# Turning x on the vector engine instead of the tensor engine in a fused graph attention kernel

**Profile.** How to read it: one execution, slowest core, us unless ns; L and a number is a source line. 1 busy time by engine, 2 the same in 40 slices (tenths; PEclk the granted TensorE clock), 3 DMA queues, 4 the chain that set the end, 5 groups by cost and what they waited for, 6 DMA issues and landing times.

```text
span 1195.9 us, 20439 instructions
## 1 busy us (share of the span) xinstructions
PE 1178.8 (99%) x6329; PEld 1010.0 (84%) x6329; DVE 895.8 (75%) x1785; ACT 462.5 (39%) x770; POOL 483.3 (40%) x1016
## 2 busy tenths in 40 slices
PE   9999999999999999999999999999999999999995
PEld 8888888888888888888888888888888888888884
DVE  5567877777877777877777877777877777787777
ACT  4333334343334344334344234344334344334342
POOL 0134344444344444335444335434335434434432
PEclk9999999999999999999999999999999999999998
DMA  6111223221223221223231223221222231222111
GB/s 213 36 63 45 80 79 97 88 85 55 79 79 97 88 93 48 79 79 97 88 97 53 70 79 97 88 97 53 70 82 93 88 97 60 70 84 86 53 62 70
DMA packets 57326, 96.14 MB, mean 80 GB/s; under 512 B 14432, under 2 KB 14560, under 8 KB 57312
## 3 DMA queue, kind: packets, MB, share of 16 engines
q1 hardware_dynamic: 57312, 95.96, 24.8%
HBM read 62.19 MB, written 33.74 MB: 80 GB/s over the span
## 4 chain that ended last, share of the span: by engine, by line
PE 97%; DVE 2%; issue 1%; POOL 0%; ACT 0%; DVEq 0%; POOLq 0%
PE ring L294 44%; PE ring L320 10%; PE ring L322 10%; PE ring L321 9%; PE gram_ps L333 5%; PE gram_ps L334 5%; PE gram_ps L335 5%; PE xt_ps L301 5%; PE turn_ps L361 2%; PE ring L391 1%; PE gram_ps L294 0%; PE turn_ps L383 0%; DVE v_lo L645 0%; PE turn_ps L294 0%; DVE stats L842 0%
## 5 line engine op out<-in xcount | busy, mean ns | idle before, releaser
L645 DVE TENSOR_TENSOR t_lo<-ring,t_hi 128x512 fp32r<-128x512 f32 x256 | 173.3, 689 | 150.9 <-ACT t_hi L522 149.5
L294 PE MATMUL ring<-xt_hi,u_hi 128*128 128x512 f32 x640 | 249.4, 390 | 0.1
L294 PE MATMUL ring<-xt_hi,u_lo 128*128 128x512 f32 x640 | 249.1, 389 | 0.0
L294 PE MATMUL ring<-xt_lo,u_hi 128*128 128x512 f32 x640 | 249.0, 389 | 0.0
L522 ACT ACTIVATE t_hi<-ring 128x512 fp32r<-128x512 f32 x256 | 153.4, 599 | 183.5 <-PE ring L294 175.9
L320 PE MATMUL ring<-wvo_hi,xt_hi 128*128 128x512 f32 x512 | 211.5, 413 | 0.0
L522 ACT ACTIVATE v_hi<-ring 128x512 fp32r<-128x512 f32 x128 | 76.7, 599 | 326.2 <-PE ring L322 326.2
L322 PE MATMUL ring<-wvo_hi,xt_lo 128*128 128x512 f32 x512 | 200.6, 392 | 0.0
L321 PE MATMUL ring<-wvo_lo,xt_hi 128*128 128x512 f32 x512 | 199.4, 390 | 0.0
L333 PE MATMUL gram_ps<-t_hi,xt_hi 128*128 128x256 f32 x512 | 147.3, 288 | 0.1
L335 PE MATMUL gram_ps<-t_hi,xt_lo 128*128 128x256 f32 x512 | 144.7, 283 | 0.0
(11 more groups left out here) (142 smaller groups left out, 2076.2 us busy)
## 6 DMA issues: line engine op xcount, KB each, us to landing
x_nodes<-in_x SPq DMA_DIRECT2D x128, 256.0 KB, 2.8
out_y<-y_nodes SPq DMA_DIRECT2D x64, 256.0 KB, 2.0
out_y<-wo_raw SPq DMA_DIRECT2D x64, 256.0 KB, 2.0
wl_raw<-coef_dram SPq DMA_DIRECT2D x31, 512.0 KB, 3.5
wg_raw<-scale_dram SPq DMA_DIRECT2D x31, 256.0 KB, 3.7
wl_raw<-in_L_gnn_W_lang SPq DMA_DIRECT2D x4, 256.0 KB, 3.6
wg_raw<-in_L_gnn_W_grav SPq DMA_DIRECT2D x1, 1024.0 KB, 8.0
wo_raw<-in_L_gnn_W_O SPq DMA_DIRECT2D x1, 1024.0 KB, 10.1
```

Of the source, the lines that this page charges most:

```text
L294: last = nc.tensor.matmul(out, lhsT, rhs, start=(n == 0), stop=(n == len(pairs) - 1))
L645: return nc.vector.tensor_tensor(out, whole, hi.bitcast(F32), ALU.subtract)
```

**Timings so far.**

- median of 3 runs: 1197.97 us (1197.61 to 1199.49)
- the profiled execution: 1198.31 us, span 1195.9 us
- TensorE busy (matmul): 1178.8 us, 99%
- VectorE busy: 895.8 us, 75%
- GpSimd busy: 483.3 us, 40%
- ScalarE busy: 462.5 us, 39%
- chain that ended last: PE 97%, DVE 2%, issue 1%
- share of `xt_ps` (L301) in that chain: 5%
- DMA: 96.14 MB, mean 80 GB/s; queue 1 24.8% of 16 engines

**Task.**

```python
z_l = einsum('bnd,ed->bne', x, W_lang); z_g = einsum('bnd,ed->bne', x, W_grav)
v = einsum('bnd,ed->bne', x, W_V)
zn = z_l / maximum(norm(z_l, axis=-1, keepdims=True), EPS)
A_l = maximum(einsum('bnd,bmd->bnm', zn, zn), 0.0) * not_eye
sq = sum(z_g * z_g, axis=-1, keepdims=True)
d2 = maximum(sq + swapaxes(sq, -1, -2) - 2.0 * einsum('bnd,bmd->bnm', z_g, z_g), 0.0)
A_g = exp(-d2 / (2.0 * sigma * sigma)) * not_eye
K = w_l * row_stochastic(A_l * adj) + (1.0 - w_l) * row_stochastic(A_g * adj)
out = layernorm(x + einsum('bnd,ed->bne', einsum('bnm,bmd->bnd', K, v), W_O))
```

**Change tried.** x is loaded as 32x32 blocks (`x_blocks`), and one VectorE instruction for each graph transposes these blocks into `xt_whole`, a tile in SBUF with features on partitions. This takes place two rounds ahead of the round's own grams, after the projections t = 1 to 4. ScalarE makes `xt_hi` in the same places, GpSimd makes `xt_lo`, which VectorE made before. The order of features differs from that of a full transpose, and the setup splits the weights in the same order. GpSimd no longer copies x: a second load brings x straight into the tile of the residual. K is summed, and its `hi` part made, after projection t = 5; the grams have one more stage of waits.

```diff
+TURN_AFTER = {1: (0,), 2: (1,), 3: (2,), 4: (3,)}
+SUM_AFTER = 5
...
-        x_nodes = [sb(f"x_nodes{i}", [P, GB, D]) for i in range(2)]
+        x_blocks = sb("x_blocks", [P, GB, J, C, Q])
+        xt_whole = sb("xt_whole", [P, C, GB, N])
...
@@ sync
-            for b in range(GB):
-                sp.dma_start(x_nodes[0][:, b], x[b]).then_inc(x_loaded[0][b], 16)
+            x_rows = x.rearrange("(i r b) (j k) d -> i r k (b j) d", r=2, b=GB, k=Q)
+            x_pairs = x.rearrange("(i r b) n d -> i r n b d", r=2, b=GB)
+            def load_blocks(rows):
+                for q in range(J):
+                    sp.dma_start(x_blocks[q * Q:(q + 1) * Q].rearrange("p b j c i -> p (b j) (c i)"),
+                                 rows[:, :, q * P:(q + 1) * P]).then_inc(blocks_loaded, 16)
...
-            def transfers(g, parity, y_before=None, x_after=None):
+            def transfers(g, parity, y_before=None, x_again=None, x_after=None):
                 if x_after is not None:
+                    sp.wait_ge(x_turned, GB * (g + 2))
+                    load_blocks(x_after)
+                if x_again is not None:
                     for b in range(GB):
-                        sp.wait_ge(x_copied, GB * g + b + 1)
-                        sp.dma_start(x_nodes[parity][:, b], x_after[b]).then_inc(x_loaded[parity][b], 16)
+                        sp.wait_ge(y_stored[b], 16 * (g - 1))
+                    sp.dma_start(y_nodes[parity], x_again).then_inc(y_loaded[parity], 16)
                 if g is not LAST:
                     scale_to_rows(g)
                     coef_to_rows(g)
                 if y_before is not None:
                     store(g - 1, 1 - parity, y_before)
@@ tensor
-            def turn_x(g, parity, b):
-                pe.wait_ge(x_loaded[parity][b], x_loads(g, parity))
-                for c in range(C):
-                    last = nc.tensor.transpose(xt_ps[:, c], x_nodes[parity][:, b, c * P:(c + 1) * P], ident[:])
-                last.then_inc(xt_made, 1)
             def grams(g, parity):
-                early, late = GRAM_ORDER[:-1], GRAM_ORDER[-1:]
+                early, middle, late = GRAM_ORDER[:-2], GRAM_ORDER[-2:-1], GRAM_ORDER[-1:]
+                pe.wait_ge(t_hi_made, NT * (g + 1) - 2)
+                pe.wait_ge(t_lo_made, NT * (g + 1) - 2)
+                gram(g, parity, 0, early)
+                gram(g, parity, 2, early)
                 pe.wait_ge(t_hi_made, NT * (g + 1) - 1)
                 pe.wait_ge(t_lo_made, NT * (g + 1) - 1)
-                gram(g, parity, 0, early)
-                gram(g, parity, 2, early)
+                gram(g, parity, 0, middle)
+                gram(g, parity, 2, middle)
                 pe.wait_ge(t_hi_made, NT * (g + 1))
                 pe.wait_ge(t_lo_made, NT * (g + 1))
                 gram(g, parity, 0, late)
...
             def iteration(g, parity, first=False, last=False):
-                if not last:
-                    pe.wait_ge(xt_lo_made, GB * (g + 1))
-                    turn_x(g + 1, 1 - parity, 0)
...
                 for b in range(GB):
-                    if not last and b:
-                        pe.wait_ge(xt_lo_made, GB * (g + 1) + b)
-                        turn_x(g + 1, 1 - parity, b)
@@ scalar
             def split_x(g, parity, b):
-                act.wait_ge(xt_made, GB * g + b + 1)
-                hi_of(xt_hi[parity][:, :, b], xt_ps[:]).then_inc(xt_hi_made, 1)
+                act.wait_ge(x_turned, GB * g + b + 1)
+                hi_of(xt_hi[parity][:, :, b], xt_whole[:, :, b]).then_inc(xt_hi_made, 1)
...
+                    act.wait_ge(v_made, GB * (g + 1))
                     for t in range(NT):
                         split_t(g + 1, t)
                         if t in NORMALISE_AFTER and not first:
                             for b in NORMALISE_AFTER[t]:
                                 normalise(g - 1, 1 - parity, b)
+                        if t in TURN_AFTER and turns:
+                            for b in TURN_AFTER[t]:
+                                split_x(g + 2, parity, b)
+                        if t == SUM_AFTER:
+                            split_k(g)
@@ vector
-            def split_x(g, parity, b):
-                dve.wait_ge(xt_hi_made, GB * g + b + 1)
-                lo_of(xt_lo[parity][:, :, b], xt_ps[:], xt_hi[parity][:, :, b]).then_inc(xt_lo_made, 1)
+            def turn_x(g, b, first=False):
+                dve.wait_ge(blocks_loaded, 16 * J * (g + 1))
+                if not first:
+                    dve.wait_ge(xt_hi_made, GB * (g - 1) + b + 1)
+                    dve.wait_ge(xt_lo_made, GB * (g - 1) + b + 1)
+                nc.vector.transpose(xt_whole[:, :, b].rearrange("p c (j k) -> p j c k", k=Q), x_blocks[:, b])\
+                    .then_inc(x_turned, 1)
...
                 for t in range(NT):
                     split_t(g + 1, t)
-                    if t == 1:
+                    if t == 0:
                         edges_gt(g)
-                sum_k(g)
+                    if t in TURN_AFTER and turns:
+                        for b in TURN_AFTER[t]:
+                            turn_x(g + 2, b)
+                    if t == SUM_AFTER:
+                        sum_k(g)
@@ gpsimd
-            def copy_x(g, parity, to_stored=True):
+            def split_x(g, parity):
                 for b in range(GB):
-                    pool.wait_ge(xt_made, GB * g + b + 1)
-                    if to_stored:
-                        pool.wait_ge(y_stored[b], 16 * (g - 1))
-                    nc.gpsimd.tensor_tensor(y_nodes[parity][:, b], x_nodes[parity][:, b],
-                                            row_scale[:, 1, 0:1].broadcast_to([P, D]), ALU.mult).then_inc(x_copied, 1)
+                    pool.wait_ge(xt_hi_made, GB * g + b + 1)
+                    nc.gpsimd.tensor_tensor(xt_lo[parity][:, :, b], xt_whole[:, :, b], xt_hi[parity][:, :, b].bitcast(F32),
+                                            ALU.subtract).then_inc(xt_lo_made, 1)
...
                     scale_edges(g)
+                    if turns:
+                        pool.wait_ge(v_made, GB * (g + 1))
+                        split_x(g + 2, parity)
```

More of the change, by code:

```diff
@@ L49 @@
 NEWTON = 3
+Q = 32
+J = N // Q
 WARM_UP = 16
@@ L93, in attention_layernorm @@
         v_lo = sb("v_lo", [P, GB, D], F32R)
-        p_diag = sb("p_diag", [P, GB, A, N])
         p_l = sb("p_l", [P, GB, N])
         q_g = sb("q_g", [P, GB, N])
-        s_l = sb("s_l", [P, GB, N])
-        m_l = sb("m_l", [P, GB, N])
         d_g = sb("d_g", [P, GB, N])
@@ L133, in attention_layernorm @@
         y_nodes = [sb("y_nodes", [P, GB, D])[:], wo_raw[:]]
+        in_wv = wv_raw[:].rearrange("p c d -> p (c d)")
+        p_diag = in_wv[:, :A * GB * N].rearrange("p (b a n) -> p b a n", a=A, b=GB)
+        s_l, m_l = (in_wv[:, (A + i) * GB * N:(A + i + 1) * GB * N].rearrange("p (b n) -> p b n", b=GB) for i in range(2))
         in_wl = wl_raw[:].rearrange("p c d -> p (c d)")
@@ L158, in attention_layernorm @@
         ring = [psum(f"ring{i}", [P, D]) for i in range(RING)]
-        xt_ps = psum("xt_ps", [P, C, N])
+        turn_s_ps = psum("turn_s_ps", [P, GB, N])
         gram_ps = psum("gram_ps", [P, GB, A, N])
@@ L181, in attention_layernorm @@
         wvo_made, wvo_hi_made, wvo_lo_made = sem("wvo_made"), sem("wvo_hi_made"), sem("wvo_lo_made")
-        x_loaded = [[sem(f"x_loaded{i}_{b}") for b in range(GB)] for i in range(2)]
+        blocks_loaded = sem("blocks_loaded")
+        y_loaded = [sem(f"y_loaded{i}") for i in range(2)]
         y_stored = [sem(f"y_stored{b}") for b in range(GB)]
-        xt_made, t_made, v_made, o_made = sem("xt_made"), sem("t_made"), sem("v_made"), sem("o_made")
+        x_turned, t_made, v_made, o_made = sem("x_turned"), sem("t_made"), sem("v_made"), sem("o_made")
         gram_made, turned = sem("gram_made"), sem("turned")
@@ L191, in attention_layernorm @@
         v_hi_made, v_lo_made = sem("v_hi_made"), sem("v_lo_made")
-        x_copied, resid_made = sem("x_copied"), sem("resid_made")
+        resid_made = sem("resid_made")
         pl_copied, diag_masked, diag_made, q_made = sem("pl_copied"), sem("diag_masked"), sem("diag_made"), sem("q_made")
@@ L210, in by_rows, with by_feature, by_chunk, y_loads @@
             return w.rearrange("(c p) d -> p c d", p=P)
-        def x_loads(g, parity):
+        def by_feature(w):
+            return w.rearrange("p (q c i) -> p c q i", c=C, i=Q)
+        def by_chunk(w):
+            return w.rearrange("p (c q i) -> p c q i", c=C, i=Q)
+        def y_loads(g, parity):
             return 16 + (g - parity) * 8
@@ L225, in _ @@
             sp.dma_start(wg_raw[:], by_rows(w_grav)).then_inc(wg_loaded, 16)
-            for b in range(GB):
-                sp.dma_start(x_nodes[0][:, b], x[b]).then_inc(x_loaded[0][b], 16)
+            x_rows = x.rearrange("(i r b) (j k) d -> i r k (b j) d", r=2, b=GB, k=Q)
+            x_pairs = x.rearrange("(i r b) n d -> i r n b d", r=2, b=GB)
```

(85 more changed lines are left out.)

**Predicted.** The prediction took TensorE, busy 99% of the span, to bound the kernel. 1198 us less 56 us for the turns gave a floor of 1142 us; 6 us of delay made 1148 us, range 1140 to 1168.

**After the run.** Change in run time: +10.2%.

| | before | changed |
|---|---|---|
| median | 1198.19 us | 1324.15 us (1314.76 to 1340.25, 4 runs) |
| ratio to before | | 1.102, 95% interval 1.096 to 1.109 |
| span of the profiled execution | 1195.9 us | 1313.0 us |
| one round | 35.72 us | 39.2 us in most, 40 to 40.5 in four, 41 us in six |

The change made the kernel 126 us slower, where 50 us faster had been forecast.

What follows compares the result with a forecast made beforehand.

Steps and rivals of the forecast that it cites:

- The saving on TensorE: On TensorE, 128 turns of x removed at 0.44 us each: about 56 us gained whole, a floor of 1142 us.
- The exchange of work: VectorE swaps 128 subtractions of 685 ns for transposes, GpSimd copies for subtractions, at about the same time.
- the delay in the projections: In the projections, added work delays the last t_lo: 0.2 us in each of 32 rounds, 6 us in all.
- The way to a slower kernel that the prediction named: Transposes of 1.3 us, late GpSimd: sum of K stops VectorE over 1.8 us a round, 1205 us; slower: 0.05.

**Why the prediction was wrong.**

**What the chip did.** The changed kernel took 1324.15 us instead of 1198.19, because ScalarE splits each block of x right behind its transpose. ScalarE's next `t_hi` stands in its stream behind that split; the split waits for VectorE's transpose; the transpose stands in VectorE's stream behind `t_lo`; and `t_lo` waits for the `t_hi` before. Four times in a round the two engines take turns in this way, 2.49 us each time, and a fifth time, 2.72 us, with the sum and split of K. Neither has more than about 1.3 us of work in such a step (ScalarE 1.8 us where a normalisation stands in it). TensorE's projections were finished 3.3 us before the operands of the grams were there. With ScalarE's split of x and of K each moved behind the next `t_hi`, and nothing else changed, the kernel took 1159.93 us: these two places in one engine's order cost 164 us.

**The saving on TensorE: right.** The prediction put one turn of x at 0.44 us from the distance of two starts, and 128 of them at 56 us, a floor of 1142 us. With both splits moved, the last full round, in which TensorE neither turns x nor waits for `t_lo`, took 33.93 us, against 35.72 us for a round before: 1.79 us for four turns, 0.45 us each. The floor was real; the waits cost more than the turns had.

**The exchange of work: right for VectorE, too low for GpSimd, and it decided nothing.** The prediction put transposes and GpSimd's subtractions at the time of what they replace. A transpose takes 700 ns, the subtraction that it replaces 685 ns. GpSimd's subtractions take 1292 ns (1510 ns with both splits moved), the copies before took 1060 to 1062. The kernel with both splits moved has all of this, and the second load of x, and is 39 us faster than the kernel before.

**The step that failed: the delay in the projections.** The prediction added up what the new work would push back ("a turn and a split of K ahead of t = 6 and t = 7 push that t_lo to 622.0 to 622.6") and put the loss at 0.2 us in each round. It took both engines' work in the stretch as two sums that run side by side. What it left out is who waits for whom: both streams run in order, so a wait in one holds up everything behind it, and the new instructions closed a ring through both. The diff shows it in two loops: `split_t; turn_x` on VectorE and `split_t; split_x` on ScalarE, in the same t. The durations known then, 0.60 us for `t_lo` and for a transpose and two ScalarE splits of 0.6 us, give about 2.4 us for one time round. The trace of before has these lines for the first two `t_lo` and `edges_gt` (L793), and for the last projection:

```profile
610.86 1.28 DVE L645 TENSOR_TENSOR t_lo<-ring,t_hi 128x512 fp32r<-128x512 f32 x2
612.06 0.68 DVE L793 SCALAR_TENSOR_TENSOR wl_raw<-e_g,mask_t 128x512 f32<-128x512 f32 x1
```
```profile
619.94 0.39 PE L294 MATMUL ring<-xt_hi,u_lo 128*128 128x512 f32 x1
```

The second `t_lo`, put behind `edges_gt` as in the diff, would start at 612.06, or at 610.3 with three subtractions of 0.6 us gone ahead of it. Four times round, the sixth `t_lo` ends at about 620.5, and with the K step and the last two `t_lo` the eighth at about 624.1; the last stage of the grams wants it at 621.1 (projections over at 618.9, three turns earlier than before, and 18 matmuls of 0.12 us). That is an estimate of 3.0 us late in each round against 1.8 us saved, near 1240 us: still too little, but on the right side, and from rows of the profile before. The changed kernel shows about 5.2 us (a round of 39.2 us, where 33.93 us are without a wait): VectorE reached the second `t_lo` about 1.2 us later in the round than worked out here, and the steps took 2.49 and 2.72 us.

**The way to a slower kernel that the prediction named was the wrong one.** It had the sum of K stop VectorE because GpSimd's scaled edges come late, for 1205 us. In the changed kernel GpSimd's scaled edges end at 632.10 (628.96 and 3.14 us), and the sum of K starts at 636.65: the ring had made VectorE so late that GpSimd was no longer in question. With only ScalarE's split of K moved later the kernel took 1285.67 us, with only its split of x 1189.88 us: 38 and 134 us less than the changed kernel, where both together give 164.

**The clock was not in the sum.** TensorE's granted clock fell to 1.2 GHz behind 23 of the 30 waits, for 3.5 us in a round of 39.2 us and for 6.8 us in one of 41 us. With 14 matmuls of no use put into each wait the kernel took 1302.89 us: 21 us less, a sixth of the loss. In most rounds the fall was hidden, since the grams then had to wait for the last two `t_lo` in any case: the round with the clock at 1.00 throughout and the one with a fall of 3.5 us both took 39.2 us.

**What is open.** With both splits moved, the time is 18 us above the floor. Its rounds take 34.5 to 34.8 us, and TensorE waits 0.4 to 0.6 us in each for the last `t_lo`, 13.7 us in all. In that kernel the sum of K, which has two inputs in SBUF, takes 1.2 us while GpSimd subtracts, 0.68 us in the kernel before. The Trainium skill, "SBUF — State Buffer", section "Who interferes with whom", says that a VectorE instruction with two SBUF inputs contends with a GpSimd instruction that reads SBUF, and one with a single SBUF input, outside its two-port modes, does not. Both agree here: the transposes, with one input, took 697 to 700 ns in every run, also beside GpSimd. Whether the sum of K accounts for those 0.4 to 0.6 us was not tried.

**What to carry to other kernels.**

Ahead of putting new work on two engines that already hand results to one another, write the two streams side by side and look for a ring: A(n) to B(n) to C(n) to D(n) to A(n+1). The length of the ring, not the larger of the two sums, is then the time of a step. Here a consumer placed one step later on one engine broke it, at no cost in work or memory, and was worth 164 us of 1324. In this profile the ring showed as engines that were all idle more than before, and as two engines whose largest common waits name each other, with nearly the same total (210.9 and 200.0 us). One such wait alone is no sign: in the kernel before, VectorE waited 149.5 us for `t_hi` and TensorE was busy 99% of the span.

**What the runs showed of the hardware.**

- A VectorE transpose of 32x32 blocks, 128x512 float32 from SBUF to SBUF, takes 700 ns, as much as a subtraction of that size (685 to 689 ns), and took 0.70 us also while GpSimd was at work (629.17 in the changed kernel, beside GpSimd's instruction from 628.96 to 632.10).
- Four 128x128 float32 transposes on TensorE cost 0.44 to 0.45 us of its time, between matmuls of 128x512 that start 0.23 us apart.
- A wait of 2.8 to 3.4 us on TensorE was followed by the lower clock in 23 rounds and not in 7 others of the same execution: a wait of 3.30 us ended at 597.73 with matmuls 0.12 us apart, and another of 3.30 us at 636.88 with 0.21 us.
- A GpSimd subtraction of 128x512 with both inputs in SBUF took 1292 ns in the changed kernel, 1510 ns in the kernel with both splits moved, where VectorE is busy 79% of the span in place of 69%.
